# Attention product with two positions of each row per matmul

### What is the reference?

```python
b, h, w, c = x.shape                       # 8, 128, 128, 192; heads = 4, c_head = 48
qkv = jnp.einsum('bhwc,cd->bhwd', x, qkv_w)
qkv = lax.conv_general_dilated(qkv, dw_w, ...)        # 3x3, one filter per channel
q, k, v = jnp.split(qkv, 3, axis=-1)
q = q.reshape(b, heads, c_head, hw)        # hw = 16384
k = k.reshape(b, heads, c_head, hw)
v = v.reshape(b, heads, c_head, hw)
q = _l2_normalize(q, axis=-1)
k = _l2_normalize(k, axis=-1)
attn = jnp.einsum('bncs,bnds->bncd', q, k) # the product that is changed
attn = attn * temperature[None]
attn = jax.nn.softmax(attn, axis=-1)
out = jnp.einsum('bncd,bnds->bncs', attn, v)
```

### What was edited?

The row of a partition is read with SEG // 2 places in the inner index, so that one matmul holds the 48 channels at two positions, 128 apart, on both sides: 64 by 96 stationary and 64 by 96 moving. The 96-by-96 result has the wanted sums at (channel, channel) places where both indices have the same position, and products of unlike positions elsewhere. There are 128 steps in place of 256, and each head's output now lies in partitions 0 to 95 of its bank. When they are done, VectorE copies both results to SBUF, and for each head two matmuls with every second column of the identity pick the two wanted 48-by-48 parts and add them, into banks 6 and 7, where the softmax reads them.

```diff
+        raw = [small[0:2 * CH, 1024 + 96 * i:1120 + 96 * i] for i in range(2)]
...
+                    dve.wait_ge(S["raw_done"], hp + 1)
+                    for s in range(2):
+                        last = nc.vector.tensor_copy(raw[s], bank[s][0:2 * CH, 0:2 * CH])
+                    last.then_inc(S["raw_taken"], 1)
                     for s in range(2):
                         r = slice(64 * s, 64 * s + CH)
                         dve.wait_ge(S["norm_done"], hp + 1)
...
-                        link(nc.vector.scalar_tensor_tensor(lg[r, :], bank[s][r, 0:CH], rq[r, :], rn[r, 1:49], ALU.mult, ALU.mult))
+                        link(nc.vector.scalar_tensor_tensor(lg[r, :], bank[6 + s][r, 0:CH], rq[r, :], rn[r, 1:49], ALU.mult, ALU.mult))
...
-                    qv = qb.rearrange("p (c u) -> p u c", u=SEG)
-                    kv = kb.rearrange("p (c u) -> p u c", u=SEG)
-                    for u in range(SEG):
+                    qv = qb.rearrange("p (c u) -> p u c", u=SEG // 2)
+                    kv = kb.rearrange("p (c u) -> p u c", u=SEG // 2)
+                    for u in range(SEG // 2):
                         for s in range(2):
                             r = slice(64 * s, 64 * s + 64)
-                            last = mm(bank[s][64 * s:64 * s + CH, 0:CH], qv[r, u, :], kv[r, u, :],
-                                      start=(u == 0), stop=(u == SEG - 1))
+                            last = mm(bank[s][0:2 * CH, 0:2 * CH], qv[r, u, :], kv[r, u, :],
+                                      start=(u == 0), stop=(u == SEG // 2 - 1))
+                    last.then_inc(S["raw_done"], 1)
+
+                    pe.wait_ge(S["raw_taken"], hp + 1)
+                    pe.wait_ge(S["v_copied"], 24 * (hp + 1))
+                    for s in range(2):
+                        for z in range(2):
+                            mm(bank[6 + s][64 * s:64 * s + CH, 0:CH], c_("ident")[0:2 * CH, z:2 * CH:2],
+                               raw[s][:, z:2 * CH:2], start=(z == 0), stop=(z == 1))
                     pe.wait_ge(S["squared"], hp + 1)
```

More of the change, by code:

```diff
@@ L309, in motif_kernel @@
                  "std_ready wide_ready col_ready gn_ready xa_loaded transposed xt_ready swapped qkv_done pre_ready "
-                 "halo_done own_halo conv_done squared v_stored norm_done nrm_ready root_ready lg_ready "
+                 "halo_done own_halo conv_done squared v_stored raw_done raw_taken norm_done nrm_ready root_ready lg_ready "
                  "exp_ready ablk_ready at_done v_loaded v_copied xr_loaded0 xr_loaded1 mixed mix_out projected "
```

### What does the profiler show before the change?

The page is one execution under the profiler, slowest core; times in us unless marked ns, Lnnn a source line. Parts: engine busy times, 40 slices in busy tenths (PEclk is TensorE's granted clock), DMA queues, the critical chain, the costliest instruction groups (busy, mean ns, idle before and its releaser), DMA issues.

```text
span 17016.3 us, 192403 instructions
## 1 busy us (share of the span) xinstructions
PE 14400.4 (85%) x75496; PEld 9220.7 (54%) x75496; DVE 11031.9 (65%) x18667; ACT 5596.6 (33%) x8880; POOL 2622.5 (15%) x1901
## 2 busy tenths in 40 slices
PE   8878899788997889978889788897888978889788
PEld 3566435664356643566435664356643566445664
DVE  8645876458764587645876458764587745877458
ACT  3323333233332333333333333333333323333333
POOL 0011300113001130011400113001130012300123
PEclk9879998789987899879998789987898878988789
DMA  2256612566125661256622566225662166621665
GB/s 74 71 141 184 152 51 71 144 182 154 50 70 146 180 156 50 68 153 175 154 52 65 159 170 154 53 65 167 165 149 56 62 173 163 147 53 62 177 166 142
DMA packets 1057368, 2054.29 MB, mean 121 GB/s; under 512 B 49186, under 2 KB 796066, under 8 KB 1056420
## 3 DMA queue, kind: packets, MB, share of 16 engines
q1 hardware_dynamic: 891556, 1192.13, 27.8%
q0 software_dynamic: 164864, 849.43, 18.2%
HBM read 1502.39 MB, written 503.32 MB: 118 GB/s over the span
## 4 chain that ended last, share of the span: by engine, by line
PE 60%; DMA 16%; DVE 13%; issue 7%; ACT 1%; POOL 1%; SPq 1%; POOLq 0%; DVEq 0%; ACTq 0%
PE bank L1221 18%; DMA arena<-x_normed,idxr 12%; PE bank L1335 11%; PE bank L1244 7%; PE bank L1285 5%; PE bank L1266 5%; DVE arena L1134 5%; DVE arena L1123 4%; PE bank L1253 4%; DMA arena<-x_normed 2%; PE bank L1315 2%; PE bank L1375 1%; DVE arena L1148 1%; PE bank L1294 1%; PE bank L1297 1%
## 5 line engine op out<-in xcount | busy, mean ns | idle before, releaser
L1375 PE MATMUL bank<-arena,cst 128*128 128x380 f32 x9120 | 3400.9, 519 | 801.1 <-DVE arena L1134 800.9
L930 DVE SCALAR_TENSOR_TENSOR arena<-arena,dwt 128x512 f32<-128x512 f32 x5376 | 3593.8, 746 | 0.0
L1221 PE MATMUL bank<-arena,diag 128*128 128x512 f32 x6912 | 3061.0, 597 | 0.0
L1375 PEld LDWEIGHTS bank<-arena,cst 128*128 128x128 f32 x9120 | 1808.8, 204 | 1978.2 <-DVE arena L1134 920.9
L826 ACT ACTIVATE arena<-arena 128x1520 f32<-128x1520 f32 (+2 forms) x1152 | 1670.7, 1452 | 3454.7 <-DVE arena L1123 3349.1
L1123 DVE SCALAR_TENSOR_TENSOR arena<-arena,small 128x1520 f32<-128x1520 f32 (+2 forms) x1152 | 2009.0, 1775 | 877.3 <-DMA arena<-x_normed,idxr 659.1
L1335 PE MATMUL bank<-arena 126*120 126x216 f32 x9728 | 1923.1, 360 | 622.3 <-ACT arena L801 399.1
L1221 PEld LDWEIGHTS bank<-arena,diag 128*128 128x128 f32 x6912 | 1278.4, 189 | 1776.6 <-issue 1770.1
L1335 PEld LDWEIGHTS bank<-arena 126*120 126x120 f32 x9728 | 1844.7, 191 | 672.3 <-issue 632.4
L640 POOL DMA_INDIRECT arena<-x_normed,idxr x896 | 1583.3, 1767 | 2809.1 <-DVE arena L1123 2700.3
L1134 DVE SCALAR_TENSOR_TENSOR arena<-arena 128x1520 bf16<-128x1520 f32 (+2 forms) x1152 | 1931.9, 1711 | 14.6 <-ACT arena L826 12.2
(11 more groups left out here) (167 smaller groups left out, 11783.2 us busy)
## 6 DMA issues: line engine op xcount, KB each, us to landing
arena<-x_normed SPq DMA_DIRECT2D x384, 756.0 KB
arena<-x_rows SPq DMA_DIRECT2D x160, 768.0 KB, 6.9
v_pieces<-arena SPq DMA_DIRECT2D x128, 768.0 KB, 3.3
arena<-v_pieces SPq DMA_DIRECT2D x192, 512.0 KB, 16.8
arena<-in_x SPq DMA_DIRECT2D x128, 768.0 KB, 5.7
x_rows<-arena SPq DMA_DIRECT2D x128, 768.0 KB, 3.9
x_rows<-arena POOLq DMA_DIRECT2D x32, 3072.0 KB, 14.2
arena<-in_x POOLq DMA_DIRECT2D x32, 3072.0 KB, 14.8
```

What stands on the lines that cost most here:

```text
L930: ins = nc.vector.scalar_tensor_tensor(a, tap(t, j), dwt[:, t, j:j + 1], a, ALU.mult, ALU.add)
L1221: last = mm(bank[6 + q % 2][:, :], diag[:, t - 6, j, :], pre[:, t, j // 3:j // 3 + 4, j % 3:j % 3 + 128], start=(j == 0), stop=(j == 8))
L1375: last = mm(dst, wgt, rows(src)[:, a:z, kj:kj + WM], start=False, stop=(k == 8), skip_group_check=True)
```

### How fast was the old version?

| What | us |
|---|---|
| time before, median of 3 (17033.9 to 17052.85) | 17037.91 |
| profiled execution: time | 17018.02 |
| profiled execution: span | 17016.3 |
| TensorE matmul busy (85% of the span) | 14400.4 |
| VectorE busy (65%) | 11031.9 |
| ScalarE busy (33%) | 5596.6 |
| attention product, line 1266, 16384 records: matmul busy | 898.3 |
| attention product: TensorE idle just before its records, put down to "issue" | 247.8 |
| channel mixing, line 1285, 4096 of its records seen: matmul busy | 898.8 |

### What did the forecast say?

TensorE alone was taken to bound each of 16 passes during the attention product; ending it about 456 to 463 and starting the mixing at 465 to 471 saves about 280 us, giving 16,760 us, range 16,600 to 16,880.

### Faster or slower?

| What | before | after |
|---|---|---|
| time, median of 4 runs each, us | 17040.7 | 16783.42 |
| profiled execution: span, us | 17016.3 | 16776.5 |
| attention product: TensorE busy, us | 898.3 | 867.2 |
| attention product: idle just before its records, us | 247.8 | 0.0 |
| attention product: records | 16384 | 8192 |

The account below looks back on a forecast made before the run.

Parts of the forecast that it names:

- 16 to 21 us per pass: Start of the channel mixing: forecast at 465 to 471 instead of 487.37 us, about 280 us gained in all.
- The gaps as late instruction blocks: Attention product: its 247.8 us of "issue" gaps were read as instruction blocks arriving late while v's reload fills the DMA engines.
- A slower pace hides the blocks: Attention product: 512 records per pass at about 107 ns each would be slow enough for the gaps to go.
- Tiles that share columns work side by side: Attention product: two 64-row tiles overlap, taken from 64-by-64 products, 8 records in 1.09 us against 1.89 us for column tiles.
- The strongest way to a slower kernel: Attention product: tiles do not overlap, 512 records at 213 ns make 109 us per pass, kernel about 17,650 us; slower 0.10.
- The number of instructions sets the pace of the product: Attention product before: about 51 ns per record at either clock, so instruction count, not streaming 48 columns, is the limit.
- 107 ns per record, 55 us per pass: Attention product after: 213 ns per record at half clock, two tiles side by side, 55 us per pass at most.
- a first part at full clock would bring 48 us per pass: Attention product after: nearer 48 than 55 us per pass if its first part runs at full clock.
- The steps behind the product: Between attention product and mixing: 1.5 us for two copies and four small matmuls; the softmax keeps its 6 us.
- The floor by the reload: Start of the mixing: the reload of v, over by 465 us in the pass shown, limits how early it can begin.

### Why was the prediction right, and where its reasons were wrong?

The main cause: the kernel is 257 us faster (17040.7 to 16783.42 us) because TensorE no longer runs out of instructions during the reload of v. Before the change the attention product lost 247.8 us, 15.5 us per pass, in such gaps; after it, nothing. The forecast of 16,760 us was 23 us below the measured time, and its 16 to 21 us per pass came out as 16.3.

**The gaps as late instruction blocks: right.** The product before stopped after 317 records in an image's first pass and 284 in its second, and then after each 128, which are 256 instructions. With the reload moved behind the product, and nothing else changed, the idle time before the product fell from 247.8 us to 0.0. During the reload the kernel before got 128 records every 11.1 to 12.8 us (from 428.89 to 441.66, 453.07 and 464.20 us) and used them up in 7.1 us. The DMA records of the trace show what it waited for: in each of the four gaps of the first pass one packet of 16,384 bytes of instructions began, 0.3 to 2.8 us after TensorE had stopped, took 1.3 to 1.7 us, and TensorE went on 1.4 to 1.6 us after its end. The same holds in all 16 passes: after each of the 69 stops of over 0.3 us in the product TensorE went on 1.35 to 1.93 us after such a packet had ended. Where the packet itself waited is not shown; that the reload delays it is shown only by the gaps going away with the reload moved.

The Trainium skill, "Runtime: NRT & Kernel Launch", section "Instruction fetch mechanics", says that an engine's instructions are streamed in blocks of 16 KiB, 256 instructions, over a DMA queue of the engine's own, and that crossing a block is mostly hidden. The 16 KiB and the 256 agree with the packets of 16,384 bytes and the 128 records here; "mostly hidden" does not hold beside the reload, where a block boundary cost 3.59 to 5.70 us.

**A slower pace hides the blocks: right.** The wide matmuls leave at 54.15 us / 512 = 106 ns per record, 13.5 us for 128, about the longest interval between blocks that a pass of the kernel before shows, 13.6 us. The margin is thin, but in none of the 16 passes did TensorE stop. The lower number of records alone is not enough: with the same 512 records per pass, read from neighbouring elements and so at 43 ns each, gaps of 3.12 and 5.50 us came back in the first pass.

**Tiles that share columns work side by side: right.** The strongest way to a slower kernel was that the two 64-row tiles take turns. With one head's product left out, 256 records took 54.15 us; with both heads 512 took 54.15 us. These two ran mostly at different clocks (half and full), but from 409 to 413 us both had the full clock, and there one head got 21 records through and two heads 41. So the tiles do not take turns.

**"The number of instructions sets the pace of the product": wrong.** The prediction read 51 ns per record at either clock as the cost of an instruction. The kernel before, with the reload out of the way and q and k read from neighbouring elements, took 24 ns per record; with the stride it took 54, and at full clock, which the faster run had, 50 (40 records in 2.00 us). What set the pace was reading elements that lie far apart in a partition, 1024 bytes before and 512 after; which of the two operands of a matmul it comes from was not separated. The change leaves that work as it was. Per tile and pass it is 512 records x (48 + 48) elements before and 256 x (96 + 96) after, 49,152 both times, and the product took 55.1 and 54.2 us with no gaps in either. With the reload held back in both, the two kernels took the same time, 17509.48 and 17508.55 us. So the wide matmuls save no TensorE time; they only need half as many instructions for the same reading.

The Trainium skill, "SBUF — State Buffer", in its note on SBUF "cachelines", says that neighbouring accesses to one 16-byte line run at full rate, that each access to a new line pays a penalty, and that 4 fp32 are how far one can stride for free. Both runs with neighbouring elements agree: 106 to 43 ns per record for 96 columns (both at full clock), 54 to 24 for 48. Strides in between were not run.

**The term "107 ns per record, 55 us per pass": right in size, by luck in its reason.** The forecast took 213 ns per record from the channel mixing at half clock (898.8 us / 4096 records make it 219) and halved it for two tiles. The product after ran at full clock and one tile still took 211.5 ns per record, as it did at half clock with one head left out. Why the mixing's records take about as long was not tested. The clock had no part in it; the forecast that a first part at full clock would bring 48 us per pass failed for this reason.

**The steps behind the product: nearly right.** Two copies and four small matmuls were given 1.5 us and took 0.89 us (462.88 to 463.77); the norms, which before ended together with the product, come behind them with another 0.53 us. The mixing starts at 469.70 us in the first pass, inside the forecast 465 to 471. The floor by the reload is real: with neighbouring elements read, the mixing waited 16.91 us for it and started at 466.95. From the product's start to the mixing that kernel took 919.0 us over the 16 passes, 57 us less than the changed one, against 64 us between its single run (16718.99 us) and the changed kernel. A faster product could gain little more while the reload stands where it does.

**The sum.** The product gives 16 x 71.6 - 867.2 = 279 us, and the stretch from its end to the mixing grows from 91.7 to 109.4 us over the 16 passes, by 18 us. That leaves 261 us, against 257 us measured between the medians. Between the two profiled executions it is 240 us, because that of the kernel before was 23 us faster than its median and that of the changed one 5 us.

### What carries over to other kernels?

Gaps called "issue" that come at a fixed count of records while a large DMA runs point to instruction supply, and packets of kind "instruction" in the DMA view of such a gap confirm it: fewer instructions for the same work close them, and moving the DMA out of the way is the quick test. Before putting a pace that ignores the clock down to instruction count, look at the strides of both operands: packing two positions into one matmul here left the elements read by stride, and so the busy time, unchanged. After such a change look for the next floor at once; here the reload that had caused the gaps lands at 464.1 us in the first pass, only 5.6 us before the mixing that needs it.

### What did the runs show of the hardware that was not expected?

- The pace of f32 matmuls whose operands are read with a stride of 512 bytes was the same at both levels of the clock: 211.5 ns per record of a 64-row tile at 0.50 (1.2 GHz, one head) and at 1.00 (2.4 GHz, both heads).
- The granted clock did not follow the time that TensorE is called busy. Both kernels with the reload held back had TensorE busy without a break in the product; the 64-by-48 records saw 0.50 (1.2 GHz) from 416 to 460 us, the 64-by-96 ones 1.00 (2.4 GHz).
- With the DMA engines otherwise idle the next 128 records were there every 3.45 to 4.01 us in a first pass, beside the reload every 11.1 to 12.8 us. TensorE went on 1.35 to 1.93 us after the packet with its next 256 instructions had ended.
